# Attention and feed-forward kernel on 8 cores: TensorE's round reordered, inputs turned by the host's layout, short rows in bf16

### Which function is being tuned?

```python
# layer 0: x attends to ctx; relu on q, k, v; no output projection
q, k, v = relu(x @ Wq + bq), relu(ctx @ Wk + bk), relu(ctx @ Wv + bv)
scores = where(mask[query], q k^T / sqrt(8), 1e-9)
x = layernorm(softmax(scores) v + x)
# layers 1 and 2: self attention, then attention to ctx
x = layernorm(x + mha(x, x));  x = layernorm(x + mha(x, ctx))   # each with wq, wk, wv, wo
x = layernorm(x + relu(x @ w1 + b1) @ w2 + b2)                  # 128 -> 512 -> 128
```

### Which lines change?

- The host passes `x` and `ctx` also turned (`turned`), and they are loaded straight into `xcT`; layer 0 has no transposes of inputs on TensorE and no copies of them on ScalarE. The plain `x` is still loaded, in two halves, for the residual.
- The rows for mask and value bias, and what they are multiplied with, are bf16; the bias is laid as three bf16 parts.
- TensorE's round has a new order: the first turn of scores, the output projection, the scores, then the weighted sum of the unit before, the turns of state and attention, and the second turn of scores. The output projection's result moves from `tail_bank` to a free part of a score bank.
- VectorE takes the maxima of all heads in one instruction, and its order changes. The normalisation of all units of layer 0 and of every second unit of layer 1 moves from VectorE to ScalarE, with a shift that GpSimd computes.
- The opening uses several banks for the first three units, and the order of the end is new.

```diff
+        def on_act(n):
+            return n < TILES or n < 2 * TILES and n % 2 == 0
+        def wait_normed(engine, n):
...
+            def load_turned(n):
+                first, count = LOADS[n][0], len(LOADS[n])
+                sp.dma_start(xcT[:, first:first + count, :, :], turned_t[:, first:first + count, :, :])\
+                    .then_inc(turned_loaded[n], 16)
+            def load_x(n):
+                sp.dma_start(state[:, n * X_HALF:(n + 1) * X_HALF, :], x_t[:, n * X_HALF:(n + 1) * X_HALF, :])\
+                    .then_inc(x_loaded[n], 16)
...
             sp.dma_start(w_qv0[:, :, :].rearrange("p m d -> p (m d)"), a["weights"][:, W_QV0:W_KQV])\
                 .then_inc(w_qv0_loaded, 16)
-            load(state, x_t, 1, 1, x_loaded[1])
-            sp.wait_ge(lay_zeroed, 1)
-            sp.dma_start(lay[0:1, 1, :], a["b_v0"].rearrange("(a n) -> a n", a=1)).then_inc(b_v_loaded, 16)
-            load(c_in, c_t, 2, 2, c_loaded[2])
-            load(state, x_t, 2, 2, x_loaded[2])
-            load(c_in, c_t, 4, 4, c_loaded[3])
-            load(state, x_t, 4, 4, x_loaded[3])
+            load_turned(1)
+            load_turned(2)
+            load_turned(3)
...
             def turn_inputs(g):
-                if g.layer == 0:
-                    pe.wait_ge(c_loaded[LOAD_OF[g.tile]], 16)
-                    pe.wait_ge(x_loaded[LOAD_OF[g.tile]], 16)
-                else:
-                    pe.wait_ge(normed_ready, g.n - TILES + 1)
-                pe.wait_ge(in_copied, g.n)
-                if g.n == 1:
-                    pe.wait_ge(ot_zeroed, 1)
-                last = nc.tensor.transpose(ot_bank[:, IN_AT:IN_AT + P], state[:, g.tile, :], ident[:, :])
-                if g.layer == 0:
-                    last = nc.tensor.transpose(ot_bank[:, IN_AT + P:IN_AT + 2 * P], c_in[:, g.tile, :], ident[:, :])
-                last.then_inc(in_turned, 1)
+                wait_normed(pe, g.n - TILES)
+                if g.n > TILES:
+                    pe.wait_ge(in_copied, g.n - TILES)
+                nc.tensor.transpose(ot_bank[:, IN_AT:IN_AT + P], state[:, g.tile, :], ident[:, :])\
+                    .then_inc(in_turned, 1)
...
                     pe.wait_ge(w_qv0_loaded, 16)
-                elif g.n == 1:
-                    pe.wait_ge(q_ready, 1)
+                    pe.wait_ge(first_x_loaded, 16)
                 last = nc.tensor.matmul(q_at(g), w_of(g, 1), xcT[:, g.tile, 0, :], start=True, stop=g.layer > 0)
                 if g.layer == 0:
                     if g.n == 0:
                         pe.wait_ge(mask_laid, 1)
-                    last = nc.tensor.matmul(q_at(g), ident[:, g.tile:g.tile + 1].to_broadcast([P, P]), lay[:, 0, :],
+                        pe.wait_ge(tile_of_set, 1)
+                    last = nc.tensor.matmul(q_at(g), tile_of[:, g.tile:g.tile + 1].to_broadcast([P, P]), lay_masks[:, :],
                                             start=False, stop=True)
-                if g.n < 2:
+                if g.n == 0:
...
             def project_values(g):
                 last = nc.tensor.matmul(v_at(g), kv_in(g), w_of(g, 2), start=True, stop=g.layer > 0)
                 if g.layer == 0:
                     if g.n == 0:
-                        pe.wait_ge(b_v_loaded, 16)
-                    last = nc.tensor.matmul(v_at(g), ident[:, 0:1].to_broadcast([P, P]), lay[:, 1, :],
+                        pe.wait_ge(bias_laid, 3)
+                    last = nc.tensor.matmul(v_at(g), one[:, :].to_broadcast([P, P]), lay_bias[:, :],
                                             start=False, stop=True)
...
-            def weigh_values(g, h):
-                pe.wait_ge(pt_ready[h], g.n + 1)
-                if h == 0:
-                    pe.wait_ge(v_ready, g.n + 1)
...
+            def weigh_values(g):
+                pe.wait_ge(v_ready, g.n + 1)
+                if g.n:
...
+                    pe.wait_ge(f_copied, g.n + 3 - G + 1)
+                if g.n - 2 >= TILES:
+                    pe.wait_ge(attn_copied, Tile(g.n - 2).later() + 1)
+                for h in range(2):
+                    pe.wait_ge(pt_ready[h], g.n + 1)
+                    for b in range(2):
+                        for c in range(HP):
+                            last = nc.tensor.matmul(
+                                ot_bank[32 * c:32 * c + 2 * VC, h * P + b * S:h * P + (b + 1) * S],
+                                Vx[:, g.slot, b, h * HP + c, :, :], PT[:, g.par, h, c, b * S:(b + 1) * S],
+                                start=True, stop=True)
+                last.then_inc(pv_done, 1)
...
             def project_out(g):
                 pe.wait_ge(attn_copied, g.later() + 1)
-                if g.n == G - 3:
-                    pe.wait_ge(attn_ready, G - 1)
-                nc.tensor.matmul(tail_bank[:, TAIL_Y:TAIL_Y + P], attnT[:, g.par, :], w_o[:, g.layer - 1, :],
+                pe.wait_ge(shift_ready[1], min(g.n + 4, G))
+                if g.later():
+                    pe.wait_ge(an.z_ready, g.n)
+                nc.tensor.matmul(score_banks[:, Y_STRIP, Y_AT:Y_AT + P], attnT[:, g.par, :], w_o[:, g.layer - 1, :],
                                  start=True, stop=True).then_inc(y_done, 1)
...
-            warm_up(20)
-            pe.wait_ge(ident_set, 1)
-            turn_first(0, c_in, c_loaded[0])
-            warm_up(4)
-            turn_first(1, state, x_loaded[0])
+            warm_up(24)
             project_keys(Tile(0))
-            warm_up(5)
+            warm_up(6)
             project_queries(Tile(0))
-            turn_inputs(Tile(1))
+            project_keys(Tile(1))
             score(Tile(0))
-            project_keys(Tile(1))
             project_queries(Tile(1))
             project_values(Tile(0))
             project_values(Tile(1))
-            turn_inputs(Tile(2))
-            turn_scores(Tile(0), 0)
-            score(Tile(1))
-            turn_inputs(Tile(3))
             project_keys(Tile(2))
             project_queries(Tile(2))
             project_values(Tile(2))
+            pe.wait_ge(ident_set, 1)
+            turn_scores(Tile(0), 0)
+            score(Tile(1))
             turn_scores(Tile(0), 1)
             for i in range(1, FFN_AT):
                 project_keys(Tile(i + 2))
                 project_queries(Tile(i + 2))
                 project_values(Tile(i + 2))
-                if exists(i - 3) and Tile(i - 3).layer:
-                    turn_attn(Tile(i - 3))
-                weigh_values(Tile(i - 1), 0)
-                weigh_values(Tile(i - 1), 1)
-                if exists(i + 3):
-                    turn_inputs(Tile(i + 3))
-                else:
-                    f_turn(0)
+                turn_scores(Tile(i), 0)
+                if i == 3:
+                    project_b_v()
                 if exists(i - 3) and Tile(i - 3).layer:
                     project_out(Tile(i - 3))
-                turn_scores(Tile(i), 0)
-                if i == 2:
-                    project_b_v()
                 score(Tile(i + 1))
+                weigh_values(Tile(i - 1))
+                if not exists(i + 3):
+                    f_turn(0)
+                elif Tile(i + 3).layer:
+                    turn_inputs(Tile(i + 3))
+                if exists(i - 2) and Tile(i - 2).layer:
+                    turn_attn(Tile(i - 2))
+                turn_scores(Tile(i), 1)
                 turn_back(Tile(i - 1))
-                turn_scores(Tile(i), 1)
...
+            def norm(g):
+                if on_act(g.n):
+                    slot = g.slot
+                    act.wait_ge(an.shift_made, sum(on_act(n) for n in range(g.n + 1)))
+                    nc.scalar.activation(state[:, g.tile, :], an.z[:, slot, :], ACT.Identity,
+                                         bias=an.shift[:, slot:slot + 1], scale=an.rstd[:, slot:slot + 1])\
+                        .then_inc(normed_by_act, 1)
...
+            act.wait_ge(lay_zeroed, 1)
+            for n in range(3):
+                act.dma_start(bias_row[32 * n:32 * n + 1, 0, :], a["b_v0"].rearrange("(a n) -> a n", a=1))\
+                    .then_inc(b_v_loaded, 16)
             act.wait_ge(consts_set, 1)
             nc.scalar.activation(table_loaded[:, :], neg_half[:, :], ACT.Exp)
...
+            exponentials(Tile(0), 0)
             for i in range(1, FFN_AT):
                 exponentials(Tile(i - 1), 1)
-                if exists(i - 3) and Tile(i - 3).layer:
-                    copy_attn(Tile(i - 3))
+                if exists(i - 5):
+                    norm(Tile(i - 5))
                 take_keys(Tile(i + 2))
                 take_queries(Tile(i + 2))
+                exponentials(Tile(i), 0)
+                if i == 1:
+                    take_values(Tile(2), 0)
+                    take_values(Tile(2), 1)
                 take_values(Tile(i + 2), 0)
+                take_values(Tile(i + 2), 1)
                 copy_ot(Tile(i - 1))
-                if exists(i + 3):
+                if not exists(i + 3):
```

(128 more changed lines are left out.)

267 lines of the change are left out of this document (120 added, 147 removed).

### What does the profiler show before the change?

How to read it: one execution, slowest core, us unless ns; L and a number is a source line. 1 busy time by engine, 2 the same in 40 slices (tenths; PEclk the granted TensorE clock), 3 DMA queues, 4 the chain that set the end, 5 groups by cost and what they waited for, 6 DMA issues and landing times.

```text
span 131.3 us, 4999 instructions; the slowest of 8 cores (129.1 to 131.3 us)
## 1 busy us (share of the span) xinstructions
PE 119.8 (91%) x1817; PEld 92.6 (71%) x1817; DVE 102.7 (78%) x288; ACT 93.4 (71%) x299; POOL 77.5 (59%) x173
## 2 busy tenths in 40 slices
PE   7898589999999999999999999999999998999660
PEld 6666567878766666776766866668767778999650
DVE  4235607499999999999888998888998687767982
ACT  4326767887688898888888788888878657567430
POOL 6013171336676778867767768667676155765862
PEclk9999999999999999999999999999999999999997
DMA  4689800000000000000000000000000000000111
GB/s 66 160 190 246 251 14 0 7 0 5 2 5 0 2 5 0 7 5 0 0 5 0 7 0 7 0 0 5 5 0 0 5 2 2 27 0 20 37 48 40
DMA packets 4266, 3.87 MB, mean 29 GB/s; under 512 B 377, under 2 KB 3714, under 8 KB 4242
## 3 DMA queue, kind: packets, MB, share of 16 engines
q1 hardware_dynamic: 4050, 3.42, 10.2%
q0 software_dynamic: 32, 0.07, 0.3%
q10 hardware_dynamic: 160, 0.07, 0.2%
HBM read 3.03 MB, written 0.52 MB: 27 GB/s over the span
## 4 chain that ended last, share of the span: by engine, by line
PE 83%; ACT 5%; issue 3%; DVE 2%; DMA 2%; POOL 1%; POOLq 0%; ACTq 0%
PE pt_bank L390 18%; PE score_banks L376 11%; PE ot_bank L404 10%; PE tail_bank L420 6%; PE proj_bank L336 5%; PE ot_bank L321 4%; PE score_banks L473 4%; PE proj_bank L356 4%; PE proj_bank L346 4%; PE proj_bank L462 3%; PE tail_bank L436 2%; DMA c_in<-ctx 2%; ACT Vx L633 2%; ACT hidT L684 1%; PE proj_bank L360 1%
## 5 line engine op out<-in xcount | busy, mean ns | idle before, releaser
L945 POOL TENSOR_TENSOR Kx<-KT,own_head 128x256 f32<-128x256 f32 x47 | 28.1, 618 | 25.1 <-ACT KT L614 25.1
L762 DVE TENSOR_REDUCE row_max<-score_banks 128x8 f32<-128x512 f32 x48 | 32.1, 676 | 10.9 <-PE score_banks L376 10.9
L642 ACT ACTIVATE PT<-pt_bank 128x512 f32<-128x512 f32 x48 | 28.7, 598 | 7.2 <-PE pt_bank L390 7.2
L390 PE MATMUL pt_bank<-ident,shifted 128*128 128x128 f32 x192 | 29.5, 276 | 1.6 <-ACT PT L642 0.6
L770 DVE TENSOR_TENSOR shifted<-score_banks,row_max 128x512 f32<-128x512 f32 x48 | 30.7, 681 | 0.0
L390 PEld LDWEIGHTS pt_bank<-ident,shifted 128*128 128x128 f32 x192 | 21.3, 141 | 6.4 <-issue 6.0
L633 ACT ACTIVATE Vx<-proj_bank 64x64 f32<-64x64 f32 x96 | 21.3, 222 | 1.7 <-PE proj_bank L360 0.6
L962 POOL TENSOR_TENSOR a_scaled<-state,wide_rows 128x128 f32<-128x128 f32 x24 | 10.9, 455 | 15.2 <-DVE state L822 15.2
L376 PE MATMUL score_banks<-Kx,QT 32*64 32x256 f32 x384 | 17.0, 410 | 0.0
L404 PE MATMUL ot_bank<-PT,Vx 128*18 128x64 f32 x768 | 15.4, 221 | 0.0
L954 POOL TENSOR_TENSOR a_rstd<-a_var_eps,neg_half 128x1 f32<-128x1 f32 x24 | 13.8, 574 | 2.0
(11 more groups left out here) (93 smaller groups left out, 221.6 us busy)
## 6 DMA issues: line engine op xcount, KB each, us to landing
wide_rows<-wide SPq DMA_DIRECT2D x1, 704.0 KB, 9.8
w<-weights SPq DMA_DIRECT2D x2, 256.0 KB, 9.5
out<-state SPq DMA_DIRECT2D x8, 64.0 KB, 1.6
w_kqv<-weights SPq DMA_DIRECT2D x1, 384.0 KB, 10.3
c_in<-ctx SPq DMA_DIRECT2D x1, 256.0 KB, 5.7
state<-x SPq DMA_DIRECT2D x1, 256.0 KB, 8.1
w_qv<-weights SPq DMA_DIRECT2D x1, 128.0 KB, 3.6
c_in<-ctx SPq DMA_DIRECT2D x1, 128.0 KB, 3.8
```

What stands on the lines that cost most here:

```text
L390: last = nc.tensor.transpose(pt_bank[:, c * P:(c + 1) * P], shifted[:, g.par, h, 2 * c:2 * c + 2, :], ident[:, :])
L642: nc.scalar.activation(PT[:, g.par, h, :, :].rearrange("p c q -> p (c q)"), pt_bank[:, :], ACT.Exp, scale=SCALE).then_inc(pt_ready[h], 1)
L762: nc.vector.tensor_reduce(row_max[:, g.par, h, :].rearrange("p (r h) -> p r h", h=OWN), scores(h), AX.X, ALU.max).then_inc(max_ready[h], 1)
L945: last = nc.gpsimd.tensor_tensor(Kx[:, g.par, b, :, :], keys, own, ALU.mult)
```

### What were the times without the change?

| | us |
|---|---|
| time, median of 3 runs (132.69 to 133.31) | 133.13 |
| the profiled execution's own time | 133.13 |
| its span, slowest core (all cores 129.1 to 131.3) | 131.3 |
| PE busy, 1817 matmuls | 119.8 (91%) |
| DVE busy | 102.7 (78%) |
| ACT busy | 93.4 (71%) |
| POOL busy | 77.5 (59%) |

### Faster or slower?

Faster: a run takes 1.3% less time than it did.

The changed kernel takes 131.31 us (median of 4 runs, 131.01 to 131.69); the kernel before, timed beside it, 133.06 us. The ratio is 0.987, with a 95% interval of 0.984 to 0.990: faster by 1.3%, where 124.5 us was forecast. The profiled execution's span is 129.2 us on the slowest core (127.7 to 129.2 over the cores) against 131.3 (129.1 to 131.3).

The account below looks back on a forecast made before the run. The prediction took TensorE to bound the steady part, VectorE close behind, with both waiting in the opening. It summed 133.1 - 5 (opening) - 3 (rounds) - 0.6 (end) = 124.5 us, range 120.5 to 129.

Parts of the forecast that it names:

- Opening: First units: removing input turns and copies, spreading units over several banks, and bf16 rows were to save 5 us.
- first scores start earlier: In the opening: the first scores were to start without waiting for input turns and copies; no separate size given.
- Rounds: Steady part, 19 rounds: each was to fall from 4.01 to 3.85 us, 3 us less in all.
- TensorE's own saving: In each steady round: one stretch of small-tile matmuls instead of two was to save TensorE 0.3 us.
- The strongest way to a slower kernel: Steady rounds at 4.3 us, 5.5 us more, opening gaining only 3: 135.5 us; any slower outcome had chance 0.04.
- cycle through the score banks: Steady part: scores, maxima, shifts with a residual between, output projection, next scores, single-buffered; feared to lift rounds to 4.3 us.
- End: Feed-forward part after the rounds: fewer waits were to save perhaps 0.6 us.

### Why was the prediction wrong?

The forecast summed three savings: 5 us in the opening, 3 us in the rounds, 0.6 us at the end, to 124.5 us. The kernel takes 131.31 us instead of 133.06. Of the 6.8 us between forecast and measurement the slowest core shows 3.2 in the rounds, 1.6 in the opening and 1.7 at the end; the other 0.3 lie outside its span.

**The main cause of the measured outcome: the opening gains, and the new round and end give part of it back.** With the new opening, layout and bf16 rows but the old round and end, the kernel takes 129.80 us, a ratio of 0.968 to the kernel before; the whole change has 0.987. The direction was right for that reason alone. Two of the three savings did not come at all, and that the first was large enough to outweigh them was partly luck.

**Opening: forecast 5 us, measured 2.5 to 3.4 at unit 4.** The maxima of units 1 and 2 moved from 7.3 to 7.7 us apart to 3.5. But the forecast laid too much on the turned inputs and their copies: with the layout changed alone the two units stayed 7.1 us apart and the kernel took 132.79 us, a ratio of 0.994, since the wait for the only projection bank (0.99 and 1.18 us) lay under the wait for the copy. More banks, the new order and the bf16 rows came on top, and no run separates these three. The rows can have only a small share between units 1 and 2: the mask row or the bias row of a unit takes 0.05 us instead of 0.22 on TensorE, which for the four rows there is an estimated 0.7 us. The forecast also had the first scores start earlier. They do not (6.62 and 6.64 us on undisturbed cores); in the changed kernel TensorE stands 0.76 to 1.75 us for the query weights. And unit 1 is 1.2 us later than before on those cores, because VectorE works on the three bf16 parts of the bias until 8.55 us and takes the first maxima at 8.58 instead of 7.43. On the slowest core TensorE's slow projections of units 1 and 2, all ahead of the second scores, make unit 1 later still.

**Rounds: forecast 3 us, measured nothing (76.42 us for 19 rounds instead of 76.20); this is the step that failed.** The forecast took 0.3 us off TensorE's round of 4.01 us and expected VectorE alone to hold the round back, so that it would fall to 3.85. Up to unit 12 VectorE is the full engine in the changed kernel, and units 4 to 12 take 30.8 us instead of 31.2. From there to unit 23 rounds grew instead, 45.6 us instead of 45.0, and what holds them is not VectorE but TensorE's wait for ScalarE. TensorE's own saving was sized well, 0.24 us. The steps of one round, without waits, are 3.79 us against 4.03: scores to the next step 0.62 instead of 0.77, the first turn of scores 0.44 instead of 0.53, the turn of attention 0.11 instead of 0.20, and the output projection, now ahead of the small tiles, 0.32 instead of 0.22. That the step ahead of the small tiles is dearer in either order fits what the Trainium skill says in "TensorEngine Tiling (Array Packing)", Key Properties: a change of the tiling mode drains the engine. No run here separates it from other causes.

What the forecast left out is where the dependence on ScalarE falls. The weighted sum and the turns of state and attention all write one bank, and ScalarE copies out of it when the last of them is done. In the old round the output projection, a turn of scores and the scores, 1.52 us of TensorE's work, lie between that bank and the turn back that needs the first copy. In the new one only one turn of scores does, 0.44 us. ScalarE takes 1.39 us for three copies and an exponential (74.00 to 75.39). So the round is scores 0.62, weighted sum and two turns 0.85, 0.34 until ScalarE starts, 1.39 of ScalarE, 0.16 to TensorE's turn, 0.44 for it and 0.32 for the output projection: 4.12 us. TensorE's path through its 0.33 us wait for the first copy has the same length.

The runs show how closely this is packed. With the turn back moved behind the projections the wait went to the keys, and a round took 4.33 us. With the input copy made first as well, and layer 2's queries last, a round took 4.06 us and the kernel 131.38, with spans no shorter than the changed kernel's; TensorE then waited 0.24 us for the exponential. With VectorE's residual moved behind both shifts the round stayed at 4.11, and with all these edits together it was 4.08. So the wait followed ScalarE's steps from the first copy to the second when TensorE's order was changed, and then to the exponential. That the exponential holds the round in the end is read from the trace only: no run removed it, and none reached a round of 3.8 us.

**The strongest way to a slower kernel that was named** (a longer cycle through the score banks, 4.3 us a round, for which the sum is 135.6 us and not 135.5) did not come in that size. After unit 12 the cycle is about 4.0 us: 2.75 from maxima to the end of the second shift (72.99 to 75.74), 0.14 to TensorE (47.57 to 47.71, where it waits for the shift), 0.32 for the output projection, 0.80 to the next maxima. That is a little below 4.12, and shortening it alone changed no round there. Ahead of unit 12 it did cost something: VectorE is busy 21.22 of 22 us from 30 to 52 us, and TensorE waits 0.16 to 0.23 us for the second shift in four rounds. With VectorE's residual moved behind both shifts units 4 to 12 took 29.86 us instead of 30.84. So 1.0 us lay in this cycle.

**End: forecast 0.6 us less, measured 1.1 more.** The forecast had no row for it. VectorE stands 2.30 us for GpSimd's root ahead of the last unit's normalisation, and TensorE 1.50 us for that. With the normalisation moved ahead of the feed-forward step that needs the root, TensorE's wait is gone, but the end fell only by 0.6 us, and the ratio, 0.982 (0.976 to 0.988), is not separable from the changed kernel's. What lengthens the rest of the end stays open.

### What carries over to other kernels?

Before TensorE's order is changed to save its own time, write down for each copy how much work lies between its producer and its consumer; here 1.52 us of such work hid the copy, and 0.44 did not. When a wait is removed, look for the next one right under it, for the same bank or from the same engine: the layout change took away a wait and found another of 0.99 us in its place. Read more than one stretch of the steady part: here VectorE is the full engine up to unit 12, and a window from 60 to 80 us does not show it. And a change of several parts is worth taking apart: here the opening alone is better than the whole by 1.5 to 2.5 us.

### What did the runs show of the hardware?

The same opening is slow on some cores and not on others. Windows of the changed kernel from 8 to 11 us on cores 0, 7 and 2 (window, length, busy PE, PEld, DVE, ACT, POOL, granted clock):

```profile
8.00:11.00 3.00, 3.00 (x23) 2.73 (x16) 2.51 (x3) 1.54 (x7) 0.93 (x2) 0.56 0.99 220
```

```profile
8.00:11.00 3.00, 1.88 (x17) 1.60 (x16) 2.90 (x5) 2.03 (x9) 0.15 (x1) 1.00 0.87 235
```

```profile
8.00:11.00 3.00, 3.00 (x21) 2.67 (x14) 2.82 (x4) 1.21 (x6) 0.80 (x2) 1.00 0.92 256
```

And what TensorE waited for ahead of it on cores 0 and 2:

```profile
6.44 0.49 PE L369 MATMUL score_banks<-xcT,w_qv 128*128 128x128 f32 x2 [1.58 <-DMA w_qv<-weights]
```

```profile
5.70 0.79 PE L369 MATMUL score_banks<-xcT,w_qv 128*128 128x128 f32 x2 [0.77 <-DMA w_qv<-weights]
```

Core 0 had waited 1.58 us for the query weights and was granted 0.56 of full speed in these 3 us and 0.50 between 9 and 11 us, which is the level of 1.2 GHz; the value projection of two matmuls took 0.74 us. Core 7 had waited 0.83 us, was granted 1.00, and took 0.44. The Trainium skill describes the two levels and that idleness brings the lower one ("TensorE: Matmul & The Clock Gate", What's actually happening); the rows of these two cores agree. The other cores but one divide the same way: cores 1, 4 and 5 waited 1.37 to 1.75 us and were granted 0.50 to 0.55, cores 3 and 6 waited 0.82 and 0.76 us and were granted 1.00. Core 2, the slowest, does not fit so simply. It had waited only 0.77 us and its granted clock reads 1.00 throughout, but its value projection took 0.74 us like core 0's, and every pair of f32 matmuls there took 0.63 to 0.80 us from 3.50 to 11.9 us. The kernel before has the same on core 1: pairs of 0.63 to 0.79 us between 5 and 10 us at a granted clock of 1.00. So the granted clock of the profile does not show every slow stretch, and the time of a known pair of matmuls does; why these cores are slow stays open.

Such differences move the start of unit 1 between 12.06 and 13.56 us over the cores, nearly as much as the whole measured gain of 1.75 us, so stretches are best compared between marks and not from zero.
